# Latent attention's front as one loop over the tiles, with rotation out of PSUM

**Profile.** One profiled execution on the slowest core, in us unless ns is written; L12 is line 12 of the kernel. 1 busy time (PEld: TensorE's weight loads), 2 busy tenths in 40 slices (PEclk: granted clock), 3 DMA queues, 4 the chain that ended last, 5 costly groups with the idle time before them and its releaser, 6 DMA issues. The chain is left out here.

```text
span 2740.4 us, 35685 instructions
## 1 busy us (share of the span) xinstructions
PE 2093.0 (76%) x12825; PEld 1475.7 (54%) x12872; DVE 1566.4 (57%) x3069; ACT 1096.9 (40%) x2222; POOL 1017.2 (37%) x1048
## 2 busy tenths in 40 slices
PE   6666759999838888847244988878999968697755
PEld 2333347667627777824113544446888845554444
DVE  6877655544445555545887555544545555355466
ACT  3255535455414444411472354532344424212534
POOL 2766517456635565632350133321223212100011
PEclk8666779999969999978666898988999989798777
DMA  3222110000024444410101000020000000010000
GB/s 136 70 59 60 40 50 19 11 12 16 5 98 144 159 147 149 138 50 0 46 0 38 2 3 3 4 101 0 1 1 1 1 1 3 13 35 1 2 37 16
DMA packets 48431, 114.59 MB, mean 42 GB/s; under 512 B 5472, under 2 KB 18144, under 8 KB 46976
## 3 DMA queue, kind: packets, MB, share of 16 engines
q1 hardware_dynamic: 46720, 108.10, 12.0%
q0 software_dynamic: 1536, 4.20, 0.5%
HBM read 100.09 MB, written 11.14 MB: 41 GB/s over the span
## 5 line engine op out<-in xcount | busy, mean ns | idle before, releaser
L1755 POOL TENSOR_SCALAR l0f_probs<-l0f_probs,l0f_tot 128x128 f32<-128x128 f32 (+1 forms) x256 | 201.6, 806 | 143.4 <-DVE l0f_tot L1706 142.8
L1977 PE MATMUL ps<-l0f_xh,l0f_wh 128*128 128x256 f32 x480 | 148.1, 308 | 49.5 <-DVE l1x_dBu L620 28.0
L1226 DVE TENSOR_REDUCE l2a_a_max<-ps 128x6 f32<-128x768 f32 x128 | 119.4, 954 | 87.6 <-PE ps L1078 87.0
L2927 POOL TENSOR_TENSOR l2x_probs<-l2x_probs,l2x_rc 128x512 f32<-128x512 f32 x64 | 66.5, 1039 | 268.1 <-DVE l2x_rc L2842 268.1
L1282 POOL TENSOR_SCALAR_AFFINE_SELECT l2a_a_probs<-l2a_a_probs 128x256 f32<-128x256 f32 (+1 forms) x192 | 88.3, 484 | 170.5 <-ACT l2a_a_probs L1188 148.6
L2092 POOL TENSOR_TENSOR l0f_wl<-l0f_raw,l0f_wh 128x1024 fp32r<-128x1024 f32 x60 | 141.7, 2373 | 17.4 <-ACT l0f_wh L2017 17.4
L1978 PE MATMUL ps<-l0f_xl,l0f_wh 128*128 128x256 f32 x480 | 139.8, 291 | 0.0
L1979 PE MATMUL ps<-l0f_xh,l0f_wl 128*128 128x256 f32 x480 | 139.8, 291 | 0.0
L1631 ACT ACTIVATE l0f_probs<-ps,l0f_neg 128x128 f32<-128x128 f32 (+1 forms) x256 | 104.3, 424 | 87.1 <-DVE l0f_neg L1696 87.1
L645 POOL TENSOR_TENSOR l1x_y<-l1x_y,l1x_hc 128x512 f32<-128x512 f32 x64 | 80.7, 1281 | 126.8 <-DVE l1x_hc L636 126.8
L1977 PEld LDWEIGHTS ps<-l0f_xh,l0f_wh 128*128 128x128 f32 x480 | 95.4, 199 | 57.4 <-issue 31.5
(11 more groups left out here) (757 smaller groups left out, 5886.6 us busy)
## 6 DMA issues: line engine op xcount, KB each, us to landing
l0f_raw<-in_e_l0f SPq DMA_DIRECT2D x60, 512.0 KB, 3.6
l0x_bc<-scratch_bc SPq DMA_DIRECT2D x32, 512.0 KB, 4.7
l0f_raw_d<-in_e_l0f SPq DMA_DIRECT2D x60, 256.0 KB, 3.7
scratch_rows<-zero SPq DMA_DIRECT2D x1, 3840.0 KB, 18.9
l0f_xb<-scratch_rows SPq DMA_DIRECT2D x15, 256.0 KB, 4.1
scratch_results<-l0f_yb SPq DMA_DIRECT2D x15, 256.0 KB, 4.3
l0f_slab<-in_g_l0f SPq DMA_DIRECT2D x8, 448.0 KB, 3.3
l1f_raw<-in_w_l1f SPq DMA_DIRECT2D x1, 3072.0 KB, 9.9
```

The source lines that it names most:

```text
L1226: dve.tensor_reduce(M[:, 2 * half:2 * half + 2, j, :], src.rearrange("p a (c n) -> p a c n", c=NB_), AX.X, ALU.max).then_inc(*unit_max.tick())
L1755: last = pool.tensor_scalar(pr[:, u % 3, a, r], pr[:, u % 3, a, r], tot[:, u % 3, qt, a:a + 1], None, ALU.mult)
L1977: pe.matmul(out, hi, xh[:, j % 2, c, :], start=c == 0, stop=False)
```

**Old kernel.**

| what | us |
|---|---|
| time, median of 3 (lowest to highest) | 2745.11 (2743.95 to 2745.90) |
| the profiled execution, its own time | 2741.67 |
| its span in the profile | 2740.4 |
| first copy of the projected queries to the last value copy (starts) | 2233.1 to 2253.6 |
| TensorE busy over the span | 2093.0 |
| VectorE busy over the span | 1566.4 |
| ScalarE busy over the span | 1096.9 |
| GpSimd busy over the span | 1017.2 |

**Task.**

```python
B, S, NH, HD, RD, LAT = 4, 128, 16, 16, 8, 64
def apply_rope(x, cos, sin):
    x1, x2 = jnp.split(x, 2, axis=-1)
    return x * c + jnp.concatenate([-x2, x1], axis=-1) * s
def attention(x, kv_d_w, q_d_w, k_u_w, v_u_w, q_u_w, rope_k_w, rope_q_w, o_w):
    kv_d, q_d = x @ kv_d_w, x @ q_d_w                      # two latents of 64
    k_p = (kv_d @ k_u_w).reshape(b, s, NH, RD)             # plain keys
    q_p = (q_d @ q_u_w).reshape(b, s, NH, RD)              # plain queries
    v = (kv_d @ v_u_w).reshape(b, s, NH, HD)
    k_r = apply_rope((x @ rope_k_w).reshape(b, s, NH, RD), cos, sin)
    q_r = apply_rope((q_d @ rope_q_w).reshape(b, s, NH, RD), cos, sin)
    k, q = concatenate([k_p, k_r]), concatenate([q_p, q_r])
    ...                                                    # causal softmax, @ v, @ o_w
h = x + attention(rmsnorm(x, ln1_w), ...)
out = h + moe(rmsnorm(h, ln2_w), ...)
```

**Change tried.** One loop over the tiles replaces the three. Tile t uses two banks: one takes plain queries, rotary queries and rotary keys (256 + 128 columns), the other plain keys and values (384). Queries and keys become one buffer `qk`. VectorE reads the rotary parts of queries and keys together from PSUM: cosine products into `qk`, sine products into `rot` (two slots), and then copies the plain queries. ScalarE copies plain keys and values. GpSimd adds the sine products to the cosine products in SBUF.

```diff
-            q, kk, vv, o = s1("q", [P, NT, D]), s1("k", [P, NT, D]), s1("v", [P, NT, 16, 32]), s1("o", [P, NT, D])
+            qk, vv, o = s1("qk", [P, 2, NT, D]), s1("v", [P, NT, 16, 32]), s1("o", [P, NT, D])
+            qk5 = qk[:, :, :, :].rearrange("p z t (h d) -> p t z h d", d=16)
...
-                xn, lo, rot = s2("xn", [P, NT, D]), s2("lo", [64, 2, TOK]), s2("rot", [P, 16, 8])
+                xn, lo, rot = s2("xn", [P, NT, D]), s2("lo", [64, 2, TOK]), s2("rot", [P, 2, 32, 8])
...
+                def banks(t):
+                    return ps[:, 2 * t % 8, :], ps[:, (2 * t + 1) % 8, :]
...
+                    pe.wait_ge(*low_sb(4))
                     for t in range(NT):
-                        if t == 0:
-                            pe.wait_ge(*low_sb(4))
-                        project_pe(k, t, ps[:, t, 0:256], lo[:, 1:2, :], w["qru"].unsqueeze(1))
-                    for t in range(NT):
-                        pe.wait_ge(*q_sb(2 * t + 2))
-                        project_pe(k, t, ps[:, t, 0:128], xT, w["rk"])
-                    for t in range(NT):
-                        pe.wait_ge(*k_sb(t + 1))
-                        project_pe(k, t, ps[:, t, 0:384], lo[:, 0:1, :], w["kvu"].unsqueeze(1))
+                        rope_ps, kv_ps = banks(t)
+                        if t >= 4:
+                            pe.wait_ge(*q_sb(t - 3))
+                            pe.wait_ge(*k_sb(3 * (t - 3)))
+                        project_pe(k, t, rope_ps[:, 0:256], lo[:, 1:2, :], w["qru"].unsqueeze(1))
+                        project_pe(k, t, rope_ps[:, 256:384], xT, w["rk"])
+                        if t >= 4:
+                            pe.wait_ge(*kv_sb(t - 3))
+                            pe.wait_ge(*v_sb(t - 3))
+                        project_pe(k, t, kv_ps[:, 0:384], lo[:, 0:1, :], w["kvu"].unsqueeze(1))
...
-                    for t in range(NT):
-                        act.wait_ge(*pj(t + 1))
-                        act.copy(q4[:, t, :, 0:8], heads(ps[:, t, 0:128], 8)).then_inc(*q_sb.tick())
-                        act.copy(q4[:, t, :, 8:16], heads(ps[:, t, 128:256], 8)).then_inc(*q_sb.tick())
-                    for t in range(NT):
-                        act.wait_ge(*pj(NT + t + 1))
-                        act.copy(k4[:, t, :, 8:16], heads(ps[:, t, 0:128], 8)).then_inc(*k_sb.tick())
-                    for t in range(NT):
-                        act.wait_ge(*pj(2 * NT + t + 1))
-                        act.copy(k4[:, t, :, 0:8], heads(ps[:, t, 0:128], 8)).then_inc(*kv_sb.tick())
+                    act.wait_ge(*ones_ok(1))
+                    for t in range(NT):
+                        act.wait_ge(*pj(3 * t + 3))
+                        act.copy(qk5[:, t, 1, :, 0:8], heads(banks(t)[1][:, 0:128], 8)).then_inc(*kv_sb.tick())
+                        act.copy(vv[:, t, :, 0:16], heads(banks(t)[1][:, 128:384], 16)).then_inc(*v_sb.tick())
...
-                    for t in range(NT):
-                        dve.wait_ge(*q_sb(2 * t + 2))
-                        rope_dve(k, q4[:, t], rot[:, :, :], 16, t % 2, 8)
-                    for t in range(NT):
-                        dve.wait_ge(*k_sb(t + 1))
-                        rope_dve(k, k4[:, t], rot[:, :, :], 16, t % 2, 8)
-                    dve.wait_ge(*ones_ok(1))
-                    for t in range(NT):
-                        dve.wait_ge(*kv_sb(t + 1))
-                        dve.tensor_copy(vv[:, t, :, 0:16], heads(ps[:, t, 128:384], 16)).then_inc(*v_sb.tick())
+                        s, r = heads(banks(t)[0][:, 128:384], 8), rot[:, t % 2]
+                        cosine = k.cos[:, t % 2, 0:8].unsqueeze(1).unsqueeze(1).to_broadcast([P, 2, 16, 8])
+                        def sine(lo):
+                            return k.sin[:, t % 2, lo:lo + 4].unsqueeze(1).to_broadcast([P, 32, 4])
+                        dve.wait_ge(*pj(3 * t + 2))
+                        if t >= 2:
+                            dve.wait_ge(*rotated(t - 1))
+                        dve.tensor_tensor(qk5[:, t, :, :, 8:16], s.rearrange("p (z h) d -> p z h d", z=2), cosine, ALU.mult).then_inc(*k_sb.tick())
+                        dve.tensor_tensor(r[:, :, 0:4], s[:, :, 4:8], sine(0), ALU.mult).then_inc(*k_sb.tick())
+                        dve.tensor_tensor(r[:, :, 4:8], s[:, :, 0:4], sine(4), ALU.mult).then_inc(*k_sb.tick())
+                        dve.tensor_copy(qk5[:, t, 0, :, 0:8], heads(banks(t)[0][:, 0:128], 8)).then_inc(*q_sb.tick())
...
+                for t in range(NT):
+                    place = qk5[:, t, :, :, 8:16]
+                    pool.wait_ge(*k_sb(3 * t + 3))
+                    pool.tensor_tensor(place, place, rot[:, t % 2].rearrange("p (z h) d -> p z h d", z=2), ALU.add).then_inc(*rotated.tick())
...
-            small_attention(k, "l2f_a_", Heads(16, 16, 16, True, NB, lambda b, kt: 2 * b + kt), q, kk, vv, o)
+            small_attention(k, "l2f_a_", Heads(16, 16, 16, True, NB, lambda b, kt: 2 * b + kt), qk[:, 0], qk[:, 1], vv, o)
```

More of the change, by code:

```diff
@@ L2954, in l2_ffn @@
     low_ps, low_sb, q_sb, k_sb, kv_sb, ones_ok = k.sig("low_ps"), k.sig("low_sb"), k.sig("q_taken"), k.sig("k_taken"), k.sig("kv_taken"), k.sig("cleared")
-    v_sb = k.sig("v_ready")
+    v_sb, rotated = k.sig("v_ready"), k.sig("rotated")
     with ExitStack() as cx:
@@ L2960, in l2_ffn @@
             s1 = k.buffers(c1, "l2f_")
-            q, kk, vv, o = s1("q", [P, NT, D]), s1("k", [P, NT, D]), s1("v", [P, NT, 16, 32]), s1("o", [P, NT, D])
-            k4, q4 = (t[:, :, :].rearrange("p t (h d) -> p t h d", d=16) for t in (kk, q))
+            qk, vv, o = s1("qk", [P, 2, NT, D]), s1("v", [P, NT, 16, 32]), s1("o", [P, NT, D])
+            qk5 = qk[:, :, :, :].rearrange("p z t (h d) -> p t z h d", d=16)
             with ExitStack() as c2:
                 s2 = k.buffers(c2, "l2f_")
-                xn, lo, rot = s2("xn", [P, NT, D]), s2("lo", [64, 2, TOK]), s2("rot", [P, 16, 8])
+                xn, lo, rot = s2("xn", [P, NT, D]), s2("lo", [64, 2, TOK]), s2("rot", [P, 2, 32, 8])
                 ln, rn, turn = Norm(k, c2, "l2f_ln", h, k.x), Norm(k, c2, "l2f_rn", xn, h), Turned(k, xT, xn, w["ln1"])
```

**Predicted.** TensorE replaces VectorE as the front's limit: 12.9 us of projections plus a 1 to 1.5 us tail end it 7.2 us earlier, and the clock may give up to 1 us. Predicted 2737.3 us, range 2734.3 to 2741.0.

**Outcome.** The kernel needs nearly the same time, 0.16% less.

| | time, us | ratio to before, 95% interval |
|---|---|---|
| kernel before, 22 runs | 2743.96 (2739.11 to 2750.51) | |
| changed kernel, 22 runs | 2739.82 (2732.53 to 2744.91) | 0.9984 (0.9977 to 0.9991) |

The ratio means 4.4 us less, with 2.5 to 6.3 us in the interval. The profiled execution of the changed kernel took 2744.91 us with a span of 2743.4: the highest of its 22 times, so the two spans cannot be compared with each other. What can be compared is the front. It is measured here from TensorE's first projection out of the latents to the end of the last operation ahead of the barrier.

The account below looks back on a forecast made before the run.

Parts of the forecast that it names:

- VectorE limits the front before; what it loses the kernel gains: Front before the change: VectorE's chain of about 20.5 us sets its end; barrier and attention wait for it.
- The rest of the kernel only shifts: Code outside the front: it only moves in time, apart from up to 1 us from the clock before the attention.
- VectorE needs 1.25 us a tile: Changed front: four VectorE operations, 0.41 us for the cosine and 0.28 for each other, 10 us in all.
- GpSimd's sum takes 0.7 us, up to 1.0: Changed front: sum scaled from 0.86 us on 320 elements to 256; up to 1.0 if the stride costs something.
- The forecast's way to a slower kernel, 3 us for each sum: Front: GpSimd's sums pace it to 2257.7 with two `rot` slots, kernel 2749 us; chance of slower by over 0.2%: 0.05.
- TensorE's projections are unchanged, 12.9 us or 1.6 a tile: Changed front: projections of 5.4 + 3.8 + 3.7 us make TensorE the limit, from about 2232.7 to 2245.6.
- The forecast put the front's end 14.1 us behind TensorE's start: Changed front: TensorE starts about 2232.7, the front ends near 2246.8 instead of 2254.0, 7.2 us less.
- The tail of 1 to 1.5 us: End of the changed front, after TensorE's projections: the last tile is rotated, summed and copied in 1 to 1.5 us.
- The clock falls less at the barrier, worth up to 1 us: Before the attention: the clock, 0.62 in the idle stretch, should fall less, which may give up to 1 us.

**Why the prediction held, and where a step of it missed.**

**Main cause.** The kernel became faster, by 4.4 us (ratio 0.9984, 0.9977 to 0.9991), because VectorE no longer does the front in one chain. Before, its sixteen in-place rotations and eight value copies took the front to 21.7 us; with cosine and sine products taken straight from PSUM, the values copied by ScalarE and the sums given to GpSimd, the front takes 16.4 us. That this division of the work is the cause is shown from both sides: with the division alone, in the three old passes, the front took 13.4 us; with the one loop alone and the old division it took 21.0. Of its pieces only GpSimd's sums were taken out on their own: with them on VectorE the front took 16.2 us, so they are not what the gain rests on. What the products from PSUM and the value copies on ScalarE each bring was not measured apart.

**VectorE limits the front before; what it loses the kernel gains: right.** 5.3 us of the front and 0.5 us behind the barrier are 5.8 in all, inside the 2.5 to 6.3 us that the timed runs allow.

**The rest of the kernel only shifts: not in the profiled executions.** The changed kernel's span was 3.0 us longer than that of before. It was 6.5 us late when the front began, won 5.3 and 0.5, then lost 5.9 in the second half of the attention, which the change leaves as it is, at a granted clock of 0.76 instead of 0.89, and won 3.6 back behind it. The variant with the sums on VectorE showed nearly the same low clock there (0.78); those with equal weight heights, with the division alone and with the loop alone did not (0.94 to 0.96). One profile each doesn't tell whether the pace of the front brings that stretch on or whether it comes and goes by itself; this stays open.

**VectorE needs 1.25 us a tile: somewhat too much.** The single estimates were near (0.43 us for the cosine, 0.28 for the others), but the four operations do not depend on each other and overlap: they start 0.34, 0.20 and 0.20 us apart, so the four take 1.02 us. In the old rotation the last operation needs the one ahead of it, and started 0.32 us behind the start of one that took 0.29. VectorE waits 0.90 us of each tile.

**GpSimd's sum takes 0.7 us, up to 1.0: right.** It took 0.72 on runs of 8 elements. The forecast's way to a slower kernel, 3 us for each sum, did not come: GpSimd waits for VectorE at every tile. The same sum on VectorE took 0.416 us, so GpSimd is 1.7 times slower. The Trainium skill, GPSIMD Engine Reference, section 3.1, "Elementwise — side-by-side cycle accounting", gives 1.96 times for a sum of 2,048 elements; here, at 256 elements, it is somewhat less. Yet with the sums moved to VectorE the front took 16.2 us, no worse, as they fit into its wait.

**TensorE's projections are unchanged, 12.9 us or 1.6 a tile: this is the step that failed.** The matmuls are the same, but their order is not, and the sum of 12.9 us has no term for that. TensorE did become the limit, as forecast, for VectorE and ScalarE wait for it at every tile; but it is a slower limit. Tile by tile, TensorE goes from 64-row weights (the latents, loaded ahead of their matmuls) to 128-row weights (`xT`) and back, where each pass before kept one height. The tiles came every 1.91 us, and the projections took 15.6 us from first to last. With the latents padded to 128 rows, and nothing else of the loop's order or banks altered, the tiles came every 1.53 us and the front fell from 16.4 to 13.5. So one change of height costs (1.91 - 1.53) / 2 = 0.19 us. With equal heights a load starts 0.22 or 0.11 us ahead of its matmul; at a change of height it starts with it. The Trainium skill, TensorEngine Tiling (Array Packing), section "Tiling Modes", says that changing the tiling mode drains TensorE, and lists 64 x 128 and 128 x 128 among the modes. The trace fits that, with 0.19 us for each change and weight loads that stop for 0.3 us in every tile; that the two heights run as these two modes is a reading, which no run here tests.

The forecast put the front's end 14.1 us behind TensorE's start; it came at 16.4. The forecast also set that start 0.4 us too late, at 2232.7 instead of 2232.3, so the front's gain fell short by 1.9 us: 5.3 instead of 7.2. That is the part of the shortfall that is shown. The total gained 4.4 us where 7.8 were forecast, and what is left of the difference lies within the interval of the timed runs. That the measured time still fell into the forecast's range, 2734.3 to 2741.0, is in part luck, for the forecast had no term for this loss: over 22 runs the kernel before took 1.2 us less than over the three that the forecast started from, and 4.4 us off those three would be 2740.7, close to the upper end.

**The tail of 1 to 1.5 us: a little less.** From the end of TensorE's last projection, 2254.4, to the end of the last sum, 2255.2, it was 0.8 us.

**The clock falls less at the barrier, worth up to 1 us: right, with 0.5 us.** Before, TensorE idled for 8.5 us, the granted clock there was 0.62, between its two levels of 1.2 and 2.4 GHz (0.5 and 1.00), and the first part of the attention ran at 0.94. After the change it stayed at 1.00, the upper level, through the barrier; that part ran at 0.99 and took 46.3 us instead of 46.8.

**What to carry to other kernels.**

When passes are merged into one loop, cost TensorE by its order too: the same matmuls took longer here where neighbours had weights of different height, 0.19 us for each change, and zero rows that made the heights equal won 2.9 us of front back. Then ask which part of a change carries it: the shorter chain on the limiting engine did the work here, and the loop that came with it, by its changes of height, cost 3 us of front. Where executions of one kernel spread by 12 us and the change is worth 5, measure it in the stretch where it acts, and take the total from many runs.

**What the runs showed of the hardware.**

- A change between 64-row and 128-row fp32 weights cost TensorE about 0.19 us at a granted clock of 1.00 (tiles every 1.91 us with two changes, every 1.53 with none). The 64-row projections padded to 128 rows by zeros cost no more themselves: 487 ns mean for 384 columns, as 489 with 64 rows, and 1.53 us a tile is also what the three passes before need together.
- Where TensorE idled long ahead of the barrier, the first part of the attention behind it ran at a lower granted clock and took longer: 46.8 us at 0.94 before, after 9.5 us of idleness, and 47.1 at 0.93 with the loop alone, after 6.1. In the four kernels in which TensorE idled 1.1 to 1.6 us there, it took 46.3 us at 0.98 to 0.99. That is one profile of each kernel.
- GpSimd's fp32 sum took 0.45 us for 128 elements and 0.72 for 256, in runs of 8 elements with a stride; VectorE's took 0.416 us for 256.
- VectorE's operations that did not depend on each other overlapped: behind one of 0.425 us the next started after 0.34, behind one of 0.281 us after 0.20.
